# Column sums of the normalised rows from ScalarE's transposed copies, and a later bias step, in a two-layer graph attention kernel

### What is the reference?

```python
h = relu(layernorm(x))
x = x + gat(h, adj)        # 16 heads, softmax over neighbours; then @ W_out + b_out, elu
h = relu(layernorm(x))     # the normalised rows of this study, "h_t"
x = x + attn(h, adj)       # z = (q @ k.T) / sqrt(512) * adj; zeros of z become -10000;
                           # softmax over all 2048 columns; relu(softmax @ v)
```

### What was edited?

- `accumulate` is gone from VectorE, and with it ScalarE's and GpSimd's waits on `summed`.
- `copy_h1T` copies the four 128-column parts of a transposed tile one by one, each with an `accum_out`. In the transposed layout this sums over a tile's rows, into `col[:, c, t]`. The tile without neighbours, whose transposes were left out before, is now transposed and copied too.
- After the loop VectorE reduces `col` over the tiles, and TensorE turns the four columns into the broadcast row sum with four matmuls against the identity. That comes behind `queries(13)`; VectorE fetches the result after the first group of scores.
- `norm_bias` moves behind `scores` for the tiles at k = 4, 6 and 8, and behind the weighing multiplication of `aggregate` at k = 12 and 13.

```diff
-        h_acc = spare[2]
+        col = spare[2][:, 0:C * T].rearrange("p (c t) -> p c t", c=C)
+        col_sum = spare[2][:, C * T:C * T + C]
...
-                    step(dve.tensor_tensor(rows, rows, w, ALU.mult))
+                    dve.tensor_tensor(rows, rows, w, ALU.mult).then_inc(weighed, 1)
+                    if tile is not None:
+                        norm_bias(tile)
+                    dve.wait_ge(weighed, HEAVY.index(k) + 1)
...
-                def accumulate(t):
-                    dve.wait_ge(h1_done, t + 1)
-                    if t == 0:
-                        dve.tensor_copy(h_acc[:, :], h_t[:, 0, :]).then_inc(summed, 1)
-                    else:
-                        dve.wait_ge(summed, t)
-                        dve.tensor_tensor(h_acc[:, :], h_acc[:, :], h_t[:, t % 2, :], ALU.add).then_inc(summed, 1)
...
-                for k in range(1, T + 2):
-                    if k - 1 < T:
-                        residual(k - 1)
-                    if 0 <= k - 2 < T:
-                        accumulate(k - 2)
+                for k in range(1, T + 1):
+                    residual(k - 1)
...
-                    if k - 1 < T:
+                    behind = k >= 2 and k + 2 in HEAVY and k not in SCORES_AT and k - 1 not in SCORES_AT
+                    if k in SCORES_AT and k - 1 not in SCORES_AT and k > 2:
+                        scores(SCORES_AT[k])
+                        norm_bias(k - 1)
+                    elif not behind:
                         norm_bias(k - 1)
...
-                        aggregate(k + 2)
+                        aggregate(k + 2, k - 1 if behind else None)
...
+                dve.wait_ge(h1T_done, T)
+                dve.tensor_reduce(col_sum, col, AX_X, ALU.add).then_inc(summed, 1)
+                constants(0, EARLY)
+                scores1(0)
                 dve.wait_ge(h_sum_mm, 1)
                 dve.tensor_copy(h_sum, bank[0]).then_inc(sums_ready, 1)
-                constants(0, EARLY)
-                scores1(0)
...
-                    act.activation(h1T(t), bank[1], ACT.Copy).then_inc(h1T_done, 1)
+                    for c in range(C):
+                        last = act.activation(h1T(t)[:, c * P:(c + 1) * P], bank[1][:, c * P:(c + 1) * P], ACT.Copy,
+                                              accum_out=col[:, c, t:t + 1])
+                    last.then_inc(h1T_done, 1)
...
-                    if k >= 2 and k - 2 != NO_SLOT:
+                    if k >= 2:
                         copy_h1T(k - 2)
...
-                            act.wait_ge(summed, t - 1)
...
-                pool.wait_ge(summed, T)
...
-                pe.wait_ge(summed, T)
+                queries(13)
+                pe.wait_ge(summed, 1)
                 pe.wait_ge(hidT_done, T)
-                pe.matmul(bank[0], ones[:, 0:P], h_acc).then_inc(h_sum_mm, 1)
-                queries(13)
+                for c in range(C):
+                    last = pe.matmul(bank[0][:, c * P:(c + 1) * P], col_sum[:, c:c + 1].to_broadcast([P, P]), ident[:, :])
+                last.then_inc(h_sum_mm, 1)
```

More of the change, by code:

```diff
@@ L53 @@
 H1T_FREE = {2: 2, 3: 2, 4: 3, 5: 3, 6: 4, 7: 4, 8: 6, 9: 8}
+HEAVY = [k for k in range(T) if SLOTS[SEQ[k]] > 1]
 GROUPS = [(6, 8, 10), (5,), (7,), (9,), (11,), (12, 14), (13, 15)]
@@ L732, in h1_no @@
         def h1_no(t):
-            return t + (t < NO_SLOT)
+            return t + 1
         def u_bank(t):
@@ L744, in sparse_layers @@
         x_late = [sem(f"x_late{t}") for t in range(T - X_EARLY)]
-        x1_stored, h_sum_mm = sem("x1_stored"), sem("h_sum_mm")
+        x1_stored, h_sum_mm, weighed = sem("x1_stored"), sem("h_sum_mm"), sem("weighed")
         z_ready, z_exp, agg_ready, a_tr, aT_done, o_done, o_ready, dot_done, base_ready, sums_ready, weights_ready, none_set = (
@@ L857, in normalise, with aggregate @@
                     step(dve.tensor_tensor(seg, seg, best_k, ALU.mult))
-                def aggregate(k):
+                def aggregate(k, tile=None):
                     t = SEQ[k]
@@ L968, in _ @@
                         lone_rows(1)
-                    if k in SCORES_AT:
+                    if k in SCORES_AT and (k - 1 in SCORES_AT or k == 2):
                         scores(SCORES_AT[k])
                     if k >= 2 and k + 2 < T:
-                        aggregate(k + 2)
+                        aggregate(k + 2, k - 1 if behind else None)
                     if k == 6:
@@ L1150, in output @@
                     act.activation(o_t[t % 4], bank[2 + t % 4], ACT.Relu).then_inc(o_ready, 1)
-                act.wait_ge(sums_ready, 1)
                 act.wait_ge(none_set, 1)
@@ L1156, in _ @@
                 exp_scores1(0)
+                act.wait_ge(sums_ready, 1)
                 base_of(0)
@@ L1385, in transposes1 @@
                     if k == 1:
-                        pe.wait_ge(h1T_done, T - 1)
+                        pe.wait_ge(h1T_done, T)
                     for c in range(C):
```

### What does the profiler show before the change?

How to read it: one execution, slowest core, us unless ns; L and a number is a source line. 1 busy time by engine, 2 the same in 40 slices (tenths; PEclk the granted TensorE clock), 3 DMA queues, 4 the chain that set the end, 5 groups by cost and what they waited for, 6 DMA issues and landing times.

```text
span 467.5 us, 6241 instructions
## 1 busy us (share of the span) xinstructions
PE 395.3 (85%) x2058; PEld 282.6 (60%) x2070; DVE 369.1 (79%) x731; ACT 246.1 (53%) x511; POOL 257.9 (55%) x268
## 2 busy tenths in 40 slices
PE   7999999997899998989959879789891998866960
PEld 3888887784777887865737546456581565423430
DVE  4999999987899999977999996898445789957300
ACT  4389777766899998924424433444432433312310
POOL 2335241242788677766757648835337787871330
PEclk9599999999899999999989998899996899995995
DMA  8989998510000123445535527632136678873451
GB/s 315 399 320 332 390 339 299 201 70 2 6 6 5 23 72 92 104 126 182 188 87 166 162 91 205 197 122 91 46 113 192 199 174 168 165 162 43 52 65 19
DMA packets 26997, 70.02 MB, mean 150 GB/s; under 512 B 7893, under 2 KB 8149, under 8 KB 24789
## 3 DMA queue, kind: packets, MB, share of 16 engines
q0 software_dynamic: 13056, 38.45, 31.5%
q1 hardware_dynamic: 13904, 31.16, 18.3%
q10 hardware_dynamic: 4, 0.00, 0.0%
HBM read 52.47 MB, written 17.13 MB: 149 GB/s over the span
## 4 chain that ended last, share of the span: by engine, by line
POOL 31%; PE 15%; issue 15%; DVE 9%; DMA 1%; ACT 1%; DVEq 0%; POOLq 0%
PE psum L1303 8%; POOL s_shared L1231 7%; PE psum L1401 5%; POOL s_shared L1254 4%; POOL out_dram L1243 4%; POOL s_x L1254 4%; POOL s_shared L1212 3%; POOL s_rs L1242 3%; POOL out_dram L1259 3%; DVE s_shared L796 2%; DVE s_shared L794 2%; POOL s_x L1249 2%; DVE s_x L810 1%; DMA w_out<-h_dram,s_near_rank 1%; POOL w_out L1254 1%
## 5 line engine op out<-in xcount | busy, mean ns | idle before, releaser
L1064 ACT ACTIVATE s_shared<-psum,seq_all 128x320 bf16<-128x320 f32 x192 | 81.7, 568 | 6.1 <-PE psum L1303 4.4
L1303 PE MATMUL psum<-s_shared 128*128 128x198 bf16 x768 | 75.2, 254 | 9.6 <-POOL s_shared L1212 9.6
L1303 PEld LDWEIGHTS psum<-s_shared 128*128 128x128 bf16 x768 | 67.9, 98 | 17.4 <-POOL s_shared L1212 9.9
L555 PE MATMUL psum<-w_seq,hT 128*128 128x272 f32 x256 | 63.8, 405 | 0.4 <-ACT w_seq L416 0.4
L1325 PE MATMUL psum<-w_out,hT 128*128 128x512 f32 x128 | 60.7, 619 | 0.4
L555 PEld LDWEIGHTS psum<-w_seq,hT 128*128 128x128 f32 x256 | 49.4, 197 | 10.3 <-ACT w_seq L416 0.5
L1347 PE MATMUL psum<-w_qk,s_early 128*128 128x257 f32 x240 | 54.5, 379 | 0.0
L1347 PEld LDWEIGHTS psum<-w_qk,s_early 128*128 128x128 f32 x240 | 44.4, 190 | 6.0
L1231 POOL DMA_INDIRECT s_shared<-seq_dram,tab x30 | 37.7, 1255 | 11.3 <-issue 8.9
L1325 PEld LDWEIGHTS psum<-w_out,hT 128*128 128x128 f32 x128 | 26.0, 203 | 25.8 <-issue 24.9
L1212 POOL TENSOR_TENSOR s_shared<-s_shared 128x1056 f32<-128x1056 f32 x16 | 31.1, 1945 | 15.2 <-DVE s_shared L796 15.2
(11 more groups left out here) (264 smaller groups left out, 756.8 us busy)
## 6 DMA issues: line engine op xcount, KB each, us to landing
adj_ring<-in_adj_dram SPq DMA_DIRECT2D x16, 1024.0 KB, 8.1
seq_dram<-seq_all POOLq DMA_DIRECT2D x16, 264.0 KB, 4.7
x_ring<-in_x_dram SPq DMA_DIRECT2D x16, 256.0 KB, 8.4
h_dram<-h_t SPq DMA_DIRECT2D x16, 256.0 KB, 2.4
w_seq<-in_L_gnn_W_seq_dram SPq DMA_DIRECT2D x1, 1024.0 KB, 5.7
w_q<-in_L_gnn_W_q_dram SPq DMA_DIRECT2D x1, 1024.0 KB, 13.7
w_k<-in_L_gnn_W_k_dram SPq DMA_DIRECT2D x1, 1024.0 KB, 15.9
w_v<-in_L_gnn_W_v_dram SPq DMA_DIRECT2D x1, 1024.0 KB, 9.0
```

Source lines behind the costliest of these rows:

```text
L555: last = pe.matmul(bank[2 + 2 * (t % 2) + i][:, 0:SX // 2], hT[:, t % 2, c * P:(c + 1) * P], w_seq[:, c, i * (SX // 2):(i + 1) * (SX // 2) ...
L1064: last = act.activation(ind[i][:, j, PAD:], bank[4 + i][:, 0:LN], ACT.Sign, bias=seq_all[:, j, D + n:D + n + 1])
L1303: last = pe.matmul(acc(i)[:, k, 0:3 * W2], ind[i][:, j, k * P:(k + 1) * P], rhs.rearrange("p t w -> p (t w)"), start=(j == 0 and k != 1), ...
```

### How long did it take before?

| quantity | value |
|---|---|
| time, median of 3 runs | 469.98 us (469.42 to 470.12) |
| profiled execution: time, span | 469.46 us, 467.5 us |
| TensorE busy | 395.3 us (85%) |
| VectorE busy | 369.1 us (79%) |
| ScalarE busy | 246.1 us (53%) |
| GpSimd busy | 257.9 us (55%) |
| first gather of the second layer issued | at 347.52 us |
| last of its gathers issued | at 413.74 us |

### What happened to the run time?

Change in run time: -1.0%.

The changed kernel takes 464.88 us (464.18 to 464.94), against 469.70 us (468.36 to 470.12) for the kernel before on the same chip: ratio 0.9899 [0.9876, 0.9922]. It is 4.8 us faster, where 3.4 us were forecast.

What follows compares the result with a forecast made beforehand. VectorE, GpSimd and TensorE were taken to hold the tile loop in turn, its end setting the kernel's. Savings of 3.0 and 0.45, about 3.4 us, gave 466.6 us, between 465.0 and 469.0.

Steps and rivals of the forecast that it cites:

- Direction: Whole kernel: forecast faster, with chance 0.76, against same 0.13 and slower 0.11.
- the loop's end as the thing that counts: First layer's tile loop: its last row store starts GpSimd's gathers, so the kernel's end moves with the loop's end.
- The sum of 3.4 us for the loop: Tile loop: 3.0 us until about 274 us plus 0.45 us until 313, about 3.4 us saved.
- A fourth: Tile loop, from 302 until 313 us: one more tile gives about 0.45 us.
- VectorE's stretch, to about 274 us: VectorE nearly always busy: two tiles save 1.07 us each, two others about 0.55 and 0.35; 3.0 us in all.
- GpSimd's stretch, 274 to 302 us: GpSimd issues without a gap and its root at 291.70 waits for no VectorE result: nothing more gained.
- TensorE's stretch from 313 us: Loop's last part: TensorE's order stands; one more set of transposes fits into its 1.50 us wait; no gain.
- ScalarE's longer copy as hidden: ScalarE's copy in four parts, about 1.8 us, 1.2 more per tile, hidden in one to three microseconds of idling.
- The rival: Longer copy delays transposed hidden rows: four TensorE-paced tiles pay 1.2 us each, 4.8 against 3.4 saved, 471.4 us; slower 0.11.

### Why the direction was right and the size was not

**The main cause.** The changed kernel took 464.88 us against 469.70, 4.8 us less. VectorE's 15 additions of 0.69 us (and the copy that began their sum) were taken off it, and the tile loop, at whose end the second layer's gathers start, became 7.15 us shorter (first gather 347.52 to 340.37 us). With the additions removed and nothing moved, the stretch from the third tile's variance to the first gather fell from 119.4 to 113.7 us, 5.7 of that gain. The moved bias steps alone made it 118.2, 1.2 us. Putting back a dead operation of about that length per tile took 4.9 us of the gain away again. Between the first gather and the last scatter of output a further 0.5 us went, no more than scatter: 105.8 us before and 105.3 after, but 106.1 in another kernel with the same executed instructions. At the end 3.5 us of the span were lost: TensorE's last jump, over the other branch of the program (the path for dense inputs, which never runs here), grew from 0.40 to 3.93 us. So 7.15 + 0.5 - 3.5 gives the span's 4.1; the rest of the 4.8 lies in time outside the profiled span and in the scatter between executions.

**Direction, and the loop's end as the thing that counts: right.** The last scatter of output moved from 453.34 to 445.69 us, 7.65 us, against 7.15 at the first gather: what the loop saved reached the end of the work.

**The sum of 3.4 us for the loop: less than half of the 7.15 measured.** This is the step that failed, together with the end of the program, which had no term (below). The sum gave the additions about 2.5 us and the moved waits 0.92. Measured are 5.7 and 1.2. Three terms were mis-sized. (A fourth, 0.45 us from 302 to 313 us, came to nothing in the changed kernel's profile and to 0.6 in that of the same executed instructions with the dense path written shorter.)

- *VectorE's stretch, to about 274 us: 3.0 us forecast, 3.7 measured* (the seventh tile's variance ready at 273.6 and 269.9 us). The forecast let two of its bias steps start when the root ended, as the kernel before showed the root, 0.95 us long. Without the addition beside it the root takes 0.56 us, and the bias waits for it less.
- *GpSimd's stretch, 274 to 302 us: "nothing more" forecast, 2.0 us measured* (gain at the eleventh tile 5.7 us). GpSimd issued without a gap, so VectorE's additions looked free. But they held GpSimd: a root of 0.89 us became 0.57, two issues of 1.44 us became 0.95, and between the ends of its roots for the seventh and the tenth tile GpSimd needed 25.30 us instead of 26.87, 1.57 less. TensorE had a part too: the kernel before ran two sets of eight matmuls slowly in that stretch (4.92 and 4.58 us, each behind about 2.9 us of idling, with the granted clock at 0.83 over the 10 us around them), the changed kernel one (5.02 us behind 3.17, clock 0.87), against 3.60 at a clock of 1.00. How the 2.0 us divide between these is not settled.
- *TensorE's stretch from 313 us: "its order stands" forecast, 1.45 us measured.* The last two tiles are not TensorE's alone: their roots stand on the way to the last row store, and each fell from 0.95 to 0.56 us, 0.78 together. The other 0.7 lies between the thirteenth and the fourteenth tile, and it is a shift between stretches: with the dense path written shorter, the same executed instructions gained 0.9 in this stretch and 0.6 in the one before.

**How much of that was GpSimd's freeing: about 1.5 us by the times, nothing by one pair of traces.** With a dead 0.68 us operation of VectorE put back per tile, the kernel took 469.20 us where the operation reads one operand from SBUF (roots of 0.56 us) and 470.70 where it reads two (roots of 0.94). That is 0.2 and 1.7 us above the kernel before beside them (469.01), where the changed kernel is 4.8 below its own. So VectorE's own 0.68 us per tile is the main price, on the path in more tiles than forecast, and the hold on GpSimd, the one difference between the two that the rows show, adds the 1.5 us between their medians. At the loop's end the one profiled execution of each does not show it: both loops are 4.9 us longer than the changed kernel's. The kernel with one operand was 1.5 us ahead up to the twelfth tile and lost it when TensorE idled 1.62 us and then ran eight matmuls in 5.19 us instead of 3.60.

**ScalarE's longer copy as hidden: right.** With the copy in one piece and the row sum left out, the stretch from the third tile's variance to the first gather took 112.0 instead of 112.3 us, no more than scatter. The size was wrong: four parts with their reads took 1.00 us to the next operation's start, against an estimate of 1.8, since each part starts 0.25 us after the one before. The rival, that the longer copy delays four tiles by 1.2 us each and the kernel takes 471.4 us, fell.

**The bias behind the weighing multiplication was never priced, rightly so.** The root then runs beside a multiplication of 1.22 or 1.75 us and takes 1.47 or 2.00; the bias still waits 0.46 us. Without that move, in a kernel with a short jump, the time was 464.33 us against 463.98, with overlapping ranges.

**TensorE's last jump: in no term of the sum.** The forecast let TensorE's added transposes and matmuls, 21 instructions, cost nothing at the end. The jump grew from 0.40 to 3.93 us, with loads of code inside it. What decides is the code and not the work, as code that nothing executes shows: shortening the dense path, with nothing else changed, brought the jump back to 0.31 us and the time to 462.51 us (462.09 to 463.27); lengthening it in the kernel before brought its jump to 3.79 us and the time to 473.08 us, ratio 1.0079 [1.0054, 1.0103]. So the loss is 2.4 us of time (464.88 against 462.51), and 3.8 in the other pair (473.08 against 469.29), for 3.6 and 3.4 us of jump. In the first pair the profiled execution with the short jump reached its last scatter of output 1.06 us later (446.75 against 445.69 us), which is most of the difference; some lies behind the span (1.8 us there, 1.5 in the changed kernel). With the forecast 3.4 us of gain and a loss of 2.4, 1.0 us would have been left. The two errors have opposite signs, and it is luck that the time came out only just below the range of 465.0 to 469.0 us. Why just these lengths of code make the jump long is not shown: 24 executed instructions fewer left it at 3.51 us, 18 fewer made it 0.30.

The Trainium skill, page "Runtime: NRT & Kernel Launch", section "Instruction fetch mechanics", says that prefetch of instructions is sequential and that a taken branch whose target isn't in the window already loaded has to fetch it by DMA first. The runs agree in that code is loaded during each long jump, of 3.5 to 4.1 us, and not during a short one, of 0.30 to 0.40; how far that window reaches no run shows.

**What stays open.** With 18 executed instructions fewer on TensorE the jump was short too (0.30 us), but all four executions took 3.2 to 3.4 us beyond their span, against 1.5 to 1.7 in the changed kernel and 1.8 to 2.0 with the shortened dense path; so that kernel, at 463.98 us, kept little of the gain. Why more code is loaded there after the jump is not known.

### What carries over to other kernels?

When an operation leaves one engine, look also at what ran beside it on its neighbour: an instruction of GpSimd that takes 0.95 us beside VectorE's additions and 0.56 without them says that "GpSimd is busy without a gap" is no proof that VectorE's time there is free. And when a branch is skipped at the end, compare the branch's own duration on each engine before and after; some 20 instructions more, or code that never runs, cost 3.5 us there, and writing the skipped path as a loop gave 2.4 us back. And where two kernels are told apart by one profile each, look at the times of all executions too: here the same instructions took 119.4 and 121.1 us for the loop in two profiles.

### What did the runs show of the hardware that was not expected?

- VectorE's additions with two operands in SBUF (0.69 us) stretch a 128x1 operation of GpSimd from 0.56 to 0.95 us: in the case of 261.18 us the addition ended at 261.87 and the root at 262.30, 0.43 later. Statistics of the same length with one operand leave it at 0.56. Beside multiplications of 1.22 and 1.75 us it takes 1.47 and 2.00. The Trainium skill, page "SBUF — State Buffer", section "Who interferes with whom", says that a VectorE instruction with two SBUF inputs contends with a GpSimd instruction that reads SBUF, and that the order of issue decides which of them waits; the rows agree, the addition being the earlier one and keeping its 0.69 us.
- Issues of indirect DMAs on GpSimd are held as well: 1.44 us beside an addition, 0.95 without. The same section infers that additions of this kind don't hold up the writing of descriptors; these rows show the issue as longer. They don't say whether it is the writing that was held or the issue's own reading of its row numbers (`tab`).
- TensorE's last jump takes 0.30 to 0.40 us or 3.5 to 4.1 us, with nothing between in any of the 14 kernels, while the other engines' jumps stay at 32 to 63 ns.
- GpSimd's drain behind the last scatter of output takes 8.35 us, before and after alike.
- ScalarE's read of an accumulator (0.21 us) lies under the next part's copy: 0.25 us from part to part.
